# A gated graph network on one core: TensorE's operand tiles get start addresses in steps of 32 bytes

## What was changed

The tiles that TensorE reads are declared in another order, and small filler tiles are put between them. Starts past the boundary, in bytes per partition: w5 0; `hn` 32; u5 and `rh` 64; w4 96; w3 192; u3 224. adj^T, `hf`, `a` and everything declared ahead of the first filler stay on it. No instruction is changed.

```diff
-        wT_hi = {n: sb(f"{n}T_hi", [P, C, D], F32R) for n in w_rows}
-        wT_lo = {n: sb(f"{n}T_lo", [P, C, D], F32R) for n in w_rows}
+        wT_hi, wT_lo = {}, {}
...
-        hn_hi = [sb(f"hn_hi{s}", [P, M, D], F32R) for s in range(SETS)]
-        hn_lo = [sb(f"hn_lo{s}", [P, M, D], F32R) for s in range(SETS)]
...
-        rh_hi, rh_lo = sb("rh_hi", [P, C, N], F32R), sb("rh_lo", [P, C, N], F32R)
         keep = sb("keep", [P, C, N])
         cand = sb("cand", [P, C, N])
+
+        wT_hi["w5"], wT_lo["w5"] = sb("w5T_hi", [P, C, D], F32R), sb("w5T_lo", [P, C, D], F32R)
+        by_32 = sb("by_32", [P, 8])
+        hn_hi = [sb(f"hn_hi{s}", [P, M, D], F32R) for s in range(SETS)]
+        hn_lo = [sb(f"hn_lo{s}", [P, M, D], F32R) for s in range(SETS)]
+        by_64 = sb("by_64", [P, 8])
+        wT_hi["u5"], wT_lo["u5"] = sb("u5T_hi", [P, C, D], F32R), sb("u5T_lo", [P, C, D], F32R)
+        rh_hi, rh_lo = sb("rh_hi", [P, C, N], F32R), sb("rh_lo", [P, C, N], F32R)
+        by_96 = sb("by_96", [P, 8])
+        wT_hi["w4"], wT_lo["w4"] = sb("w4T_hi", [P, C, D], F32R), sb("w4T_lo", [P, C, D], F32R)
+        by_192 = sb("by_192", [P, 24])
+        wT_hi["w3"], wT_lo["w3"] = sb("w3T_hi", [P, C, D], F32R), sb("w3T_lo", [P, C, D], F32R)
+        by_224 = sb("by_224", [P, 8])
+        wT_hi["u3"], wT_lo["u3"] = sb("u3T_hi", [P, C, D], F32R), sb("u3T_lo", [P, C, D], F32R)
```

## The program it belongs to

```python
h0 = relu(layernorm(x))
h = h0
for _ in range(3):
    a_in = einsum('nm,bmd->bnd', adj, h)
    a_out = a_in                       # both matrices are adj
    av = concatenate([a_in, a_out], -1)
    z  = sigmoid(av @ w3.T + b3 + h @ u3.T + c3)
    r  = sigmoid(av @ w4.T + b4 + h @ u3.T + c3)
    hv = tanh(av @ w5.T + b5 + (r * h) @ u5.T + c5)
    h  = (1 - z) * h + z * hv
out = x + h
```

## Baseline

| | before |
|---|---|
| time, median of 3 runs | 935.59 us (935.5 to 935.76) |
| profiled execution, its own time | 935.58 us |
| its span | 933.8 us |
| TensorE busy | 927.2 us (99%) |
| TensorE weight loads busy | 768.0 us (82%) |
| VectorE busy | 704.6 us (75%) |
| ScalarE busy | 492.1 us (53%) |
| chain that ended last, share of TensorE | 99% |
| granted TensorE clock, mean | 0.999 |

### Its profile

The page is one execution under the profiler, slowest core; times in us unless marked ns, Lnnn a source line. Parts: engine busy times, 40 slices in busy tenths (PEclk is TensorE's granted clock), DMA queues, the critical chain, the costliest instruction groups (busy, mean ns, idle before and its releaser), DMA issues.

```text
span 933.8 us, 11967 instructions
## 1 busy us (share of the span) xinstructions
PE 927.2 (99%) x4112; PEld 768.0 (82%) x4112; DVE 704.6 (75%) x1243; ACT 492.1 (53%) x812; POOL 23.3 (2%) x26
## 2 busy tenths in 40 slices
PE   9999999999999999999999999999999999999997
PEld 8888888888888888888888888888888888888886
DVE  6868877678777787778877688766887579866765
ACT  4655455545655455545554455555554555555543
POOL 2000000000000000000000000000000000000000
PEclk9999999999999999999999999999999999999999
DMA  6221342213322233232232313313233222331112
GB/s 226 91 91 45 117 155 91 90 67 117 130 90 90 80 122 112 90 112 83 97 135 77 123 71 106 133 74 112 90 112 133 71 87 90 135 120 60 46 46 91
DMA packets 55503, 93.55 MB, mean 100 GB/s; under 512 B 7232, under 2 KB 40512, under 8 KB 55360
## 3 DMA queue, kind: packets, MB, share of 16 engines
q1 hardware_dynamic: 55488, 93.35, 27.9%
HBM read 44.05 MB, written 40.89 MB: 91 GB/s over the span
## 4 chain that ended last, share of the span: by engine, by line
PE 99%; DVE 0%; issue 0%; ACT 0%; POOL 0%; POOLq 0%; DVEq 0%
PE bank L349 98%; PE bank L487 1%; PE bank L394 0%; PE bank L383 0%; DVE h_last L695 0%; DVE cand L693 0%; DVE x_out L701 0%; PE bank L362 0%; ACT cand L603 0%; PE bank L370 0%; POOL ident L319 0%; POOL ident L316 0%; POOLq L319 0%; POOL minus_half L317 0%; DVEq L692 0%
## 5 line engine op out<-in xcount | busy, mean ns | idle before, releaser
L756 DVE TENSOR_TENSOR rh<-r_buf,hf 128x512 f32<-128x512 f32 x96 | 65.6, 690 | 133.5 <-ACT r_buf L563 133.5
L349 PE MATMUL bank<-adjT_hi,hn_hi 128*128 128x512 f32 x384 | 149.6, 390 | 0.1
L349 PE MATMUL bank<-adjT_hi,hn_lo 128*128 128x512 f32 x384 | 149.4, 389 | 0.0
L349 PE MATMUL bank<-adjT_lo,hn_hi 128*128 128x512 f32 x384 | 149.4, 389 | 0.0
L588 ACT ACTIVATE cand<-bank,gate_bias 128x512 f32<-128x512 f32 x94 | 64.9, 691 | 100.1 <-PE bank L349 100.0
L501 ACT ACTIVATE a_hi<-bank 128x512 fp32r<-128x512 f32 x96 | 56.8, 593 | 108.3 <-PE bank L349 108.3
L563 ACT ACTIVATE r_buf<-bank,gate_bias 128x512 f32<-128x512 f32 x96 | 66.2, 690 | 68.7 <-PE bank L349 68.7
L614 DVE TENSOR_TENSOR a_lo<-bank,a_hi 128x512 fp32r<-128x512 f32 x96 | 65.3, 682 | 41.6 <-ACT a_hi L501 41.6
L501 ACT ACTIVATE u_kept<-bank 128x512 f32<-128x512 f32 x96 | 57.5, 599 | 72.8 <-PE bank L349 72.8
L349 PEld LDWEIGHTS bank<-adjT_hi,hn_hi 128*128 128x128 f32 x384 | 72.1, 188 | 15.2 <-issue 0.3
L349 PEld LDWEIGHTS bank<-adjT_hi,hn_lo 128*128 128x128 f32 x384 | 72.1, 188 | 15.0
(11 more groups left out here) (87 smaller groups left out, 1849.8 us busy)
## 6 DMA issues: line engine op xcount, KB each, us to landing
h_bounce<-h_blocks SPq DMA_DIRECT2D x47, 512.0 KB, 2.6
h_nodes<-h_bounce SPq DMA_DIRECT2D x188, 128.0 KB, 2.8
x_in<-in_x SPq DMA_DIRECT2D x16, 512.0 KB, 4.4
x_out<-x_in SPq DMA_DIRECT2D x16, 512.0 KB, 2.9
f_bounce<-f_blocks SPq DMA_DIRECT2D x15, 512.0 KB, 2.6
f_feats<-f_bounce SPq DMA_DIRECT2D x60, 128.0 KB, 2.8
out<-x_out SPq DMA_DIRECT2D x14, 512.0 KB, 2.7
w_rows<-in_L_gnn_w_w SPq DMA_DIRECT2D x3, 512.0 KB, 8.2
```

What stands on the lines that cost most here:

```text
L349: last = pe.matmul(dst[:, :], w, m, start=start and i == 0, stop=stop and i == len(passes) - 1, skip_group_check=onto)
L756: dve.tensor_tensor(rh[:, c, :], r_buf[:, c, :], hf[s][:, c, :], ALU.mult).then_inc(rh_ready, 1)
```

## Timing with the edit

Slower: a run takes 2.1% more time than it did.

| | before | after |
|---|---|---|
| time, median | 935.64 us (935.5 to 935.76, 4 runs) | 955.17 us (955.06 to 955.26, 4 runs) |
| ratio, with its 95% interval | 1 | 1.0209 (1.0196 to 1.0221) |
| span of the profiled execution | 933.8 us | 953.2 us |
| TensorE busy | 927.2 us | 946.8 us |
| weight loads busy | 768.0 us | 768.3 us |

What follows compares the result with a forecast made beforehand. TensorE was taken to bound the kernel from first aggregation to last candidate product. Of 19 us (4.7 ns on 4032 products), a third, 1.6 ns each, was the likeliest gain: 6.5 us off 935.6, giving 929 us, range 914 to 938.

Steps and rivals of the forecast that it cites:

- A slower kernel: Whole kernel: the outcome slower by over 0.2%, chance 0.19, against 0.50 for faster and 0.31 for within 0.2%.
- TensorE's pace alone could move the end: First aggregation to last candidate product: TensorE's own chain of waits, 888.37 us; VectorE and ScalarE have slack.
- moved starts change the pace through the weight load beside the streamed product: All TensorE products: the weight load and the streamed operand of the product beside it hinder each other.
- unequal starts ease the hindrance between the load and the stream in part: Products with moved stationary tiles: unequal starts partly relieve load and stream; likeliest gain 1.6 ns each, 6.5 us.
- the third of 4.7 ns: All 4032 products: likeliest gain, 1.6 ns each, 6.5 us; the full 4.7 ns would be 19 us.
- The early aggregation's 231.1 ns against 226.4 at the end: Intervals between product starts: slower early while much else used memory, so 4.7 ns came and went with other accesses.
- The way named as strongest for the slower side: Starts 32 or 96 bytes off cost one more access per read, about 1 ns on 3456 products: 939 us; slower 0.19.
- the 4.7 ns: Part of the product interval said to come and go with other accesses; worth 19 us over 4032 products.
- The first page's 215.7 ns between products of 512 columns: The skill's interval between products; by it complete relief would be an estimated 43 us, though no row showed it.

## Review

### Why the prediction was wrong

The prediction said that the new starts would save 6.5 us, to 929 us; the kernel took 955.17 us, 19.5 us more than before. A slower kernel had been given a chance of 0.19.

The main cause: TensorE streams one product's 128 x 512 operand while it loads the next product's stationary tile, and a run of such products settles at a slower pace when the two tiles start at different positions within 256 bytes. All kinds were alike before and ran at 226.7 ns a product; the change gave the stationary tiles starts 32 to 224 bytes away from the streamed ones, and the pace fell to 229.9 to 233.3 ns for four kinds of six. With only the stationary tiles moved by 64 bytes the kernel took 961.64 us against 935.61; with streamed and stationary tiles moved by the same 64 bytes it took 935.64.

- That TensorE's pace alone could move the end was right. Busy time of TensorE rose by 19.6 us, the time by 19.5 us, and no wait appeared.
- That moved starts change the pace through the weight load beside the streamed product was right in place. With the state alone moved by 32 bytes, the first slow interval was the product before the first moved one, 235.0 ns against 226.7, while the moved tile was being loaded. It isn't a fixed price of each unequal pair, though: with u5 and r*h alone moved by 64 bytes, the unequal intervals at the two switches were 225.8 ns, and the long intervals came behind them.
- The step that failed is that unequal starts ease the hindrance between the load and the stream in part. It was an assumption about the sign with no row behind it, and so was the third of 4.7 ns that it was sized at. Unequal starts make it worse: 233.3 ns at a distance of 64 bytes on every product. The equal starts of the kernel before gave the shortest settled pace that any run here showed.
- The size came from a wrong reading as well. The early aggregation's 231.1 ns against 226.4 at the end was put down to other users of memory. Like intervals came in the middle of the run wherever positions switched: with u5 and r*h alone moved by 64 bytes, ten of the u5 intervals averaged 231 ns. In the kernel before, the early products follow a break: 128-column transposes stand between them. Its early products with w3 show it: ten intervals of (26.28 - 23.97) / 10 = 231 ns, then (27.87 - 26.28) / 7 = 227 ns. In whole nanoseconds the ten are 235, 234, 236, 224, 231, 235, 229, 232, 231, 227; all but the first lie within 1 ns of those with u5 in the run with u5 and r*h moved (229.2, 233.3, 235.8, 224.2, 230.8, 235.8, 228.3, 232.5, 230.8, 226.7). The rows below this list show what else was at work.
- The way named as strongest for the slower side, one more access for a start off the boundary, 1 ns on each moved tile, gave the right sign by the wrong mechanism, and that was luck: with every tile 64 bytes off the boundary nothing was lost. Its 1 ns had no row behind it, and its 3456 products are all with moved weights, while those at 32 or 96 bytes, which it named, are 1728. Its price, 939 us, was too low because unequal starts cost up to 6.7 ns a product, and because the steps between kinds cost too: w5, which wasn't moved, lost 1.7 ns a product in getting back from the w3 before it.
- The new order of the tiles had no part in it: the same order without the fillers took 935.72 us.

Three stretches of the kernel before (its length, then busy time and number of instructions of TensorE, weight loads, VectorE, ScalarE and GpSimd, the granted clock, the busy share of the transfers, GB/s):

```profile
14.14:16.22 2.08, 2.08 (x10) 1.69 (x9) 0.69 (x1) 0.33 (x1) 1.19 (x1) 1.00 0.85 345
23.97:26.28 2.31, 2.31 (x11) 1.88 (x10) 2.31 (x6) 0.70 (x2) 0.00 (x0) 1.00 0.01 4
26.28:27.87 1.59, 1.59 (x9) 1.31 (x7) 1.49 (x3) 1.11 (x2) 0.00 (x0) 1.00 0.80 330
```

The first is the early aggregation, at 231 ns a product, with the transfers 85% busy. But the second ran at 231 ns too with the transfers 1% busy, and the third at the even 227 ns with the transfers 80% busy and VectorE busy for 1.49 of 1.59 us. So the 4.7 ns was TensorE getting back into an even rhythm after a break, not contention with others.

The Trainium skill ("TensorE: Matmul & The Clock Gate", step-by-step on the phases of a matmul) says that TensorE has two independent read ports of SBUF, one for the streamed operand and one for the weights, and "SBUF — State Buffer" (who interferes with whom) that "PE and ACT never wait on anyone". The trace doesn't contradict the second as to other engines: from the third slot on, intervals repeated within 1 ns beside whatever ran. As to the first, the two reads of TensorE itself aren't independent in their pace here: 226.7 against 233.3 ns by the start positions alone. The first page's 215.7 ns between products of 512 columns wasn't reached as a settled pace in any run here.

What stays open: which part of the memory or of TensorE makes one wait for the other. The runs show that it depends on the two positions modulo 256 bytes, and on where the sequence stood before. As recorded, it is the product that starts late and not the load that lasts longer: with the stationary tiles moved by 64 bytes a load of the aggregation took 187 ns and its product started 44 ns after the load's end; before the change these were 188 and 36 ns. Distances of 128 and 160 bytes weren't tried, nor whether another distance beats equal starts.

### What to carry to other kernels

Where TensorE is busy all the time with fp32r products of 512 columns, give every tile that it reads, stationary or streamed, the same start modulo 256 bytes, and check for small tiles declared in between; which common start it is doesn't matter, as far as 0 and 64 bytes show. Compare starts from product to product in the timeline: TensorE's busy share was 99% in both kernels, and the modelled length of the aggregation's products rose only from 390 to 396 ns. Where sets of tiles differ in position, each switch between them costs some intervals as well, so keep equal positions across kinds, not only within a pair.

### What the runs showed of the hardware

- A product with fp32r operands and 512 columns settled at 226.7 ns beside the load of the next 128 x 128 tile with equal starts, at 233.3 ns with the stationary tile 64 bytes on, at 231.6 and 235.0 ns in turn (233.3 on average) at 32 bytes, at 228.9 on average at 192 bytes (in the changed kernel, once settled with w3), and at 226.7 again at 256 bytes.
- 233.3 - 226.7 = 6.67 ns, which is 16 periods of the granted clock (1.00 of 2.4 GHz).
- After a break or a switch of positions the intervals run through a sequence from 224 to 236 ns, for up to ten products, before they are even. It repeated from slot to slot, and nine intervals of it after a switch were within 1 ns of nine after a break at the start of the run.
- Which large-scale place in SBUF a tile has, with the same position within 256 bytes, made no difference in one run: 935.72 against 935.61 us with many tiles elsewhere.
